# A graph-attention kernel for 32 batches on one core: the last two batches leave the loop's pattern for an end written out by hand

## The chip, the cores and the metric

The kernel runs on one core of a Trainium2 chip. The metric is the time of one execution in microseconds (us) on the device; lower is better.

## The reference, cut to what matters

x has 32 batches of 256 tokens by 384 features, adj is a 256 by 256 Boolean mask for each batch, and the four weights are 384 by 384. There are 6 heads of 64 features.

```
q, k, v = heads(x @ Wq + bq), heads(x @ Wk + bk), heads(x @ Wv + bv)
scores = einsum('bhqd,bhkd->bhqk', q, k) / sqrt(64)
probs = softmax(scores + where(adj, 0, -9e15), axis=-1)
ctx = einsum('bhqk,bhkd->bhqd', probs, v)
out = layernorm(x + ctx @ Wf + bf)          # eps 1e-5, no scale, no shift
```

All of it is float32.

## The kernel before

Every engine has its own program, written by hand, and the programs meet in semaphores. The work is cut by batch n (0 to 31) and staged in slots s. Slot s holds the scores and softmax of batch s, the projections q, k and v of batch s + 1, the output product of batch s - 2 and the context of batch s - 1; a batch's layer norm is finished in slot s + 3. Slots 4 to 27 are a hardware loop over pairs of slots, the others (0 to 3, and 28 to LAST = 34) are written out by `run`. In `slot`, `has(n)` leaves out what lies outside batches 0 to 31, so that slot 31 has no projections, and slots 32 to 34 hold nothing but the context, output products and layer norms that are left.

Float32 products are made of three products of rounded parts (`product3`, L225 to L232): high by high, low by high and high by low, 9 matmuls for a result of 128 by 384. Only the context product (`context`, L279 to L300) and one product at the start (`shift_product`, L324) use plain float32 operands.

What one batch n needs, in its order:

- TensorE: `scores` (36 matmuls, L277) into the six banks bank_s0 to bank_s5, one for each head.
- VectorE: `mask_scores` (L473), which reads a head's bank, adds the mask and writes `probs`; ScalarE: `exps` (L378) on it; VectorE: `invert` (L480), one over the row sums; GpSimd: `divide` (L604).
- The transposition of the probabilities, which the context product needs with the keys on the partitions: VectorE turns every 32 by 32 block in place (`turn_blocks`, L493, out `blocks`, two buffers by the parity of n), and the SyncE queue then moves the blocks to their partitions with 16 DMAs (`move_blocks`, L183 to L192, 96 KB each, into `probsT`, of which there is one buffer). The moves of batch n wait for the last `turn_blocks` and for the context of batch n - 1 (`c_mm[1]`), which reads `probsT`.
- TensorE: `context` (12 matmuls, which the trace shows as 24, L295) into bank_c; ScalarE `ctx_high` (L407) and VectorE `ctx_low` (L485) split it in two parts.
- TensorE: `out_product` (L302 to L318, 2 by 9 matmuls, listed at L231), row half j = 0 into bank_s5 and j = 1 into bank_s0; it waits for both parts of `ctx_low`.
- VectorE: `add_resid` (L504), `layer_norm` (L509 to L513), GpSimd `inv_std` (L610), VectorE `normalise` (L518), and a store of the whole batch by the SyncE queue (L180).

Every engine works strictly in its own order; what decides when something can start is the order written in `slot` and the wait ahead of it. SyncE's order in a slot is: loads, store of batch s - 3, moves of batch s. VectorE's order in slot 31 is: the six `mask_scores`, then `turn_blocks` mixed with `invert` and with the two `ctx_low` of batch 29. In the slots 31 to 33 TensorE has: scores(31), out_product(29), context(30); then out_product(30), context(31); then out_product(31).

Of the kernel before, what the change touches and what calls it, by code (L numbers as in the profile page):

```python
# [8 lines left out]
F32 = mybir.dt.float32  # L9
# [4 lines left out]
P = 128  # L14
B, T, H = 32, 256, 384
HEADS = 6
D = H // HEADS
# [10 lines left out]
LOOP = (4, 28)  # L28
LAST = B + 2

# [3 lines left out]

def build(nc, xT, x, adj, wq, wk, wv, wf, bias_cols, bf, out):
    with ExitStack() as ctx:
        def sb(name, shape, dt=F32):
            return ctx.enter_context(nc.sbuf_tensor(name, shape, dt))

        def pair(name, shape, dt=F32):  # L40
            return [sb(f"{name}{i}", shape, dt) for i in range(2)]
# [4 lines left out]
        def sem(name):  # L46
            return ctx.enter_context(nc.semaphore(name))
# [34 lines left out]

        probsT = sb("probsT", [P, J, QUADS, HEADS, J, BLOCK])
        ctx_hi = sb("ctx_hi", [P, C, T], F32R)
        ctx_lo = sb("ctx_lo", [P, C, T], F32R)
        y = pair("y", [P, J, H])
        stats = sb("stats", [P, J, 6])
# [10 lines left out]
        w_in = sems("w_in", len(PARTS))  # L98
        bcol_in, bf_in = sem("bcol_in"), sem("bf_in")
        xT_in, x_in, adj_arrived = sems("xT_in", 2), sems("x_in", 2), sems("adj_arrived", 2)  # L100
# [3 lines left out]
        zeros_done, half_done = sem("zeros_done"), sem("half_done")  # L104
        bv_rep_done, shift_mm, shift_done = sem("bv_rep_done"), sem("shift_mm"), sem("shift_done")

        s_mm, c_mm = sems("s_mm", HEADS), sems("c_mm", 2)
# [16 lines left out]
        def wait(engine, semaphore, batches, apart=False):  # L124
# [3 lines left out]
            if not isinstance(batches, int) or batches > 0:  # L128
                engine.wait_ge(semaphore, batches)

        def dmas(n, par):

            return n * 8 + (16 - 8 * par)
# [21 lines left out]
        def _(sp):  # L155
# [27 lines left out]
            def move_blocks(n, par):  # L183

                after = n + 1
                wait(sp, blocks_done, after, apart=True)
                wait(sp, c_mm[1], n)
                for i in range(QUADS):
                    for r in range(QUADS):
                        sp.dma_start(probsT[r * BLOCK:(r + 1) * BLOCK, :, i].rearrange("p k h j b -> p k (h j b)"),  # L190
                                     blocks[par][i * BLOCK:(i + 1) * BLOCK, :, r].rearrange("p k h j b -> p k (h j b)")
                                     ).then_inc(moved[par], 16)  # L192
# [24 lines left out]
            load_adj(1, 1)  # L217
            load_xT(2, 0)
            run(sp, slot)
            for par in range(2):  # L220
                sp.wait_ge(stored[par], 16 * (B // 2))

        @block.tensor
        def _(pe):
# [77 lines left out]
            def out_product(n, j):  # L302
                rows = slice(j * P, (j + 1) * P)
                if j == 0:
                    wait(pe, ctx_lo_done[0], n + 1)
                    wait(pe, ctx_lo_done[1], n + 1)

                    if has(n + 2):
                        wait(pe, masked[5], n + 3)
                elif has(n + 3):  # L310

                    wait(pe, qk_out_done[0], n + 4)
                else:
                    wait(pe, masked[0], B)
                product3(bank_s[(5, 0)[j]][:, 0:H],
                         lambda i: (ctx_hi[:, i, rows], w_hi["f"][:, i, :]),
                         lambda i: (ctx_hi[:, i, rows], w_lo["f"][:, i, :]),
                         lambda i: (ctx_lo[:, i, rows], w_hi["f"][:, i, :])).then_inc(o_mm[j], 1)  # L318
# [26 lines left out]
            def slot(s, par, after):  # L345
# [15 lines left out]
                if has(s - 1):  # L361
                    for c in range(C):
                        context(s - 1, c, 1 - par)

            opening()
            run(pe, slot)

        @block.scalar
        def _(act):
# [58 lines left out]
            def slot(s, par, after):  # L428
# [18 lines left out]
                if more:  # L447
# [3 lines left out]
                    for j in range(J):  # L451
                        copy_v(s + 1, j, 1 - par)

            opening()
            run(act, slot)

        @block.vector
        def _(dve):
# [39 lines left out]
            def add_resid(n, j, par):  # L498
                wait(dve, o_mm[j], n + 1)
                if j == 0:  # L500
                    wait(dve, resid_done, n + 1)
                    if not isinstance(n, int) or n >= 2:
                        dve.wait_ge(stored[par], dmas(n - 2, par))
                dve.tensor_tensor(y[par][:, j, :], bank_s[(5, 0)[j]][:, 0:H], resid[par][:, j, :], ALU.add  # L504
                                  ).then_inc(y_done[j], 1)
# [28 lines left out]
            def slot(s, par, after):  # L534
# [40 lines left out]
                if has(s - 2):  # L575
                    for j in range(J):
                        add_resid(s - 2, j, par)
                        layer_norm(s - 2, j, par)

            opening()  # L580
            run(dve, slot)

        @block.gpsimd
        def _(pool):
# [64 lines left out]
            low(5)  # L649
            run(pool, slot)  # L650


# [26 lines left out]
```

## Time and profile before

| | |
|---|---|
| median of 3 runs | 619.98 us (619.88 to 621.79) |
| the profiled execution | 620.09 us, of which its span is 618.3 us |
| TensorE busy (matmul) | 589.4 us, 95% of the span |
| TensorE's mean granted clock | 0.986 of full speed |
| ScalarE, VectorE, GpSimd busy | 403.8, 469.2 and 475.1 us |
| chain of waits: share of TensorE | 89% |

The span is the time between the first and the last thing that the profiler records. "Busy" counts instructions of an engine, not waits. The chain of waits follows the work back from the last instruction to what released it. A granted clock of 1.00 is 2.4 GHz, 0.50 is 1.2 GHz. By slices of the span TensorE is busy nine tenths or more from the second slice on to the 37th, and five tenths in each of the last three; the slices are 15.5 us long.

### The profile page before, as it was taken

The numbers are of one execution on the slowest core, as the hardware profiler recorded it, in microseconds if no ns is written. First come the engines' busy times: TensorE is split into PE (matmuls) and PEld (weight loads), VectorE is DVE, ScalarE is ACT, GpSimd is POOL, SyncE is SP. The second block draws the span as 40 slices with busy tenths as digits, with TensorE's granted clock in tenths as the row PEclk, the third lists the DMA queues.
The fourth block names the chain that finished last, engine by engine and source line by source line (L and its number), as shares of the span: only waits on it lengthen the run. The fifth ranks groups of instructions, "written<-read, shape, count | busy, mean of one in ns | idle before, by whom it ended". The sixth has DMA issues, their size and how long they took to land.

```text
span 618.3 us, 15133 instructions
## 1 busy us (share of the span) xinstructions
PE 589.4 (95%) x4818; PEld 537.1 (87%) x4818; DVE 469.2 (76%) x1576; ACT 403.8 (65%) x1222; POOL 475.1 (77%) x423
## 2 busy tenths in 40 slices
PE   8799999999999999999999999999999999999555
PEld 7789999999898999989899998989999899999543
DVE  3476777787878788787878878887887977778753
ACT  5787666678666667866666786666678666667400
POOL 1898788878788887878888787888978788897521
PEclk9999999999999999999999999999999999999788
DMA  7045556665556566656556655655666565556543
GB/s 251 31 98 148 143 159 158 165 160 153 147 156 157 156 164 161 155 145 156 157 157 163 163 151 146 159 157 156 163 169 148 148 156 154 163 134 155 138 117 102
DMA packets 70295, 93.07 MB, mean 151 GB/s; under 512 B 10496, under 2 KB 66176, under 8 KB 70272
## 3 DMA queue, kind: packets, MB, share of 16 engines
q1 hardware_dynamic: 70272, 92.78, 57.2%
q8 instruction: 12, 0.20, 0.1%
q14 instruction: 11, 0.09, 0.0%
HBM read 29.82 MB, written 12.58 MB: 69 GB/s over the span
## 4 chain that ended last, share of the span: by engine, by line
PE 89%; POOL 4%; SPq 2%; DVE 2%; DMA 1%; issue 1%; ACT 0%; POOLq 0%
PE bank_s L231 63%; PE bank_c L295 15%; PE bank_s L277 11%; SPq L190 2%; DMA wv_raw<-wv_dram 1%; POOL qk_lo L616 1%; POOL probs L604 1%; DVE probs L473 1%; POOL xT_lo L587 1%; POOL wf_lo L593 0%; POOL wv_lo L593 0%; DMA probsT<-blocks 0%; DVE blocks L493 0%; SPq L174 0%; DVE ctx_lo L485 0%
## 5 line engine op out<-in xcount | busy, mean ns | idle before, releaser
L604 POOL TENSOR_TENSOR probs<-probs,inv 128x512 f32<-128x512 f32 x192 | 195.9, 1041 | 93.9 <-DVE inv L480 93.9
L378 ACT ACTIVATE probs<-probs,least 128x256 f32<-128x256 f32 x384 | 190.8, 499 | 14.5 <-DVE least L473 14.4
L473 DVE CUSTOM_DVE_ANT_0 probs<-bank_s,mask 128x256 f32<-128x256 f32 x384 | 140.3, 414 | 38.6 <-PE bank_s L277 38.6
L493 DVE STREAM_TRANSPOSE blocks<-probs 128x512 f32<-128x512 f32 x192 | 133.7, 701 | 36.4 <-POOL probs L604 36.4
L616 POOL TENSOR_TENSOR qk_lo<-qk,qk_hi 128x512 fp32r<-128x512 f32 x96 | 128.6, 1353 | 12.3 <-ACT qk_hi L401 12.2
L414 ACT COPY v<-bank_s 128x384 f32<-128x384 f32 x64 | 27.6, 482 | 154.8 <-PE bank_c L295 151.4
L295 PE MATMUL bank_c<-probsT,v 128*64 128x256 f32 x768 | 92.1, 390 | 5.0 <-DMA probsT<-blocks 5.0
L231 PE MATMUL bank_s<-xT_hi,wq_hi 128*128 128x256 f32 x288 | 84.0, 293 | 4.0 <-POOL xT_lo L587 1.5
L295 PEld LDWEIGHTS bank_c<-probsT,v 128*64 128x64 f32 x768 | 53.3, 139 | 37.4 <-issue 9.6
L231 PE MATMUL bank_s<-xT_hi,wk_hi 128*128 128x256 f32 x288 | 80.8, 281 | 0.0
L231 PE MATMUL bank_s<-xT_lo,wk_hi 128*128 128x256 f32 x288 | 80.7, 280 | 0.0
L231 PE MATMUL bank_s<-xT_hi,wk_lo 128*128 128x256 f32 x288 | 80.7, 280 | 0.0
L231 PE MATMUL bank_s<-xT_lo,wq_hi 128*128 128x256 f32 x288 | 80.3, 280 | 0.0
L231 PE MATMUL bank_s<-xT_hi,wq_lo 128*128 128x256 f32 x288 | 80.3, 280 | 0.0
L231 PE MATMUL bank_s<-wf_hi,ctx_hi 128*128 128x384 f32 x192 | 66.2, 345 | 10.0 <-DVE ctx_lo L485 10.0
L378 ACT ACTIVATION_READ_ACCUMULATOR probs<-probs,least 128x1 f32 x384 | 72.1, 188 | 0.0
L231 PE MATMUL bank_s<-wv_lo,xT_hi 128*128 128x384 f32 x192 | 64.5, 338 | 3.0 <-POOL wv_lo L593 3.0
L231 PE MATMUL bank_s<-wf_lo,ctx_hi 128*128 128x384 f32 x192 | 65.9, 343 | 0.0
L231 PE MATMUL bank_s<-wf_hi,ctx_lo 128*128 128x384 f32 x192 | 65.9, 343 | 0.0
L231 PE MATMUL bank_s<-wv_hi,xT_hi 128*128 128x384 f32 x192 | 64.5, 337 | 0.0
L231 PE MATMUL bank_s<-wv_hi,xT_lo 128*128 128x384 f32 x192 | 64.4, 337 | 0.0
L598 POOL TENSOR_TENSOR resid<-resid,shift 128x768 f32<-128x768 f32 x32 | 59.0, 1845 | 6.0 <-DMA resid<-x_dram 5.9
(57 smaller groups left out, 1425.7 us busy)
## 6 DMA issues: line engine op xcount, KB each, us to landing
probsT<-blocks SPq DMA_DIRECT2D x512, 96.0 KB, 2.1
xT_raw<-xT_dram SPq DMA_DIRECT2D x32, 384.0 KB, 3.2
resid<-x_dram SPq DMA_DIRECT2D x32, 384.0 KB, 4.6
out_dram<-y SPq DMA_DIRECT2D x32, 384.0 KB, 5.0
adj_in<-adj_dram SPq DMA_DIRECT2D x32, 64.0 KB, 2.8
wv_raw<-wv_dram SPq DMA_DIRECT2D x1, 576.0 KB, 6.8
wf_raw<-wf_dram SPq DMA_DIRECT2D x1, 576.0 KB, 7.8
wq_raw<-wq_dram SPq DMA_DIRECT2D x1, 384.0 KB, 5.3
```

The lines of the kernel that those rows point to most:

```text
L190: sp.dma_start(probsT[r * BLOCK:(r + 1) * BLOCK, :, i].rearrange("p k h j b -> p k (h j b)"), blocks[par][i * BLOCK:(i + 1) * BLOCK, :, r] ...
L231: last = pe.matmul(o, *three[i](c), start=(n == 0), stop=(n == len(ops) - 1))
L277: last = pe.matmul(bank_s[2 * c + e][:, j * T:(j + 1) * T], a[rows, c, 0, cols], b[rows, c, 1, :], start=(i == 0), stop=(i == 2))
L295: last = pe.matmul(bank_c[e * D:(e + 1) * D, c * T:(c + 1) * T], v[par][:, kc, h * D:(h + 1) * D], probsT[:, kc, :, h].rearrange("p i j b ...
L378: e = act.activation(probs[:, h, j, :], probs[:, h, j, :], ACT.Exp, bias=least[:, h, j:j + 1], scale=-1.0, accum_out=total[:, h, j:j + 1])
L414: act.copy(v[par][:, j, :], bank_s[3 + j][:, 0:H]).then_inc(v_done[j], 1)
L473: m = dve.tensor_tensor_reduce(probs[:, h, j, :], bank_s[h][:, j * T:(j + 1) * T], mask[par][:, j, :], -SCALE, LEAST_START, ALU.add, ALU.m ...
L493: t = dve.transpose(blocks[par][:, :, :, h].rearrange("p k r j b -> p j (k r) b"), probs[:, h].rearrange("p j (m a) -> p j m a", a=BLOCK))
L587: pool.tensor_tensor(xT_lo[par][:], xT_raw[par][:], xT_hi[par][:].bitcast(F32), ALU.subtract).then_inc(x_lo_done, 1)
L598: pool.tensor_tensor(resid[par][:], resid[par][:], shift[:].unsqueeze(1).to_broadcast((P, J, H)), ALU.add).then_inc(resid_done, 1)
L604: pool.tensor_tensor(probs[:, h], probs[:, h], inv[:, h, :].unsqueeze(2).to_broadcast((P, J, T)), ALU.mult).then_inc(probs_done[h], 1)
L616: pool.tensor_tensor(qk_lo[:, c], qk[:, c], qk_hi[:, c].bitcast(F32), ALU.subtract).then_inc(qk_done[c], 1)
```

## The change

- Slots 0 to 30 are as before; slot 31 and the three behind it are replaced by a function `end` on each engine. Only two things within the slots change: the moves of batch 30 read `blocks[0]` and write `blocks[1]` (called `moved_late`) instead of `probsT`, and wait for the moves of batch 29 to have landed instead of for the context of batch 29; and one more DMA of 64 KB ahead of slot 0 loads an identity matrix.
- Batch 31 is transposed on TensorE: `turn_head` makes four 128 by 128 transposes for a head into a bank, and ScalarE copies the bank out (`head_out`) into the memory of `probsT`, seen as `turned`. VectorE's six `turn_blocks` and the 16 moves of batch 31 are gone.
- Batch 31's context goes to bank_s4 and bank_s5, and its two parts to the memory of `qk_hi` and `qk_lo`, so that it has not to wait for bank_c, `ctx_hi` and `ctx_lo`.
- The last three output products go to banks 0 and 1 (batches 29 and 30) and 2 and 3 (batch 31).
- VectorE's `ctx_low` of batch 29 stand between the `mask_scores` of batch 31, and ScalarE's `ctx_high` of batch 29 ahead of its `exps`. The store of batch 31 is made of two, one for each row half.

The diff, cut to its core:

```diff
@@ move_blocks, on SyncE
                 wait(sp, blocks_done, after, apart=True)
-                wait(sp, c_mm[1], n)
+                if isinstance(n, int) and n == B - 2:
+                    to = moved_late
+                    sp.wait_ge(moved[1 - par], moves(n - 1, 1 - par))
+                else:
+                    to = probsT
+                    wait(sp, c_mm[1], n)
@@ run
-            for s in range(LOOP[1], LAST + 1):
+            for s in range(LOOP[1], B - 1):
                 slot(s, s % 2, s + 1)
@@ on SyncE, behind run
+            n = B - 1
+            load_x(n - 1, 1 - n % 2)
+            store(n - 3, 1 - n % 2)
+            load_x(n, n % 2)
+            store(n - 2, n % 2)
+            store(n - 1, 1 - n % 2)
+            for j in range(J):
+                sp.wait_ge(normed[j], B)
+                sp.dma_start(out[n:n + 1].rearrange("b (j p) d -> p (b j) d", p=P)[:, j], y[n % 2][:, j]
+                             ).then_inc(stored[n % 2], 16)
@@ on TensorE
+            def turn_head(h, to):
+                pe.wait_ge(probs_done[h], B)
+                if h < 4:
+                    pe.wait_ge(masked[to], B)
+                else:
+                    pe.wait_ge(turned_out, h - 3)
+                for kc in range(J):
+                    for j in range(J):
+                        at = (kc * J + j) * P
+                        last = pe.transpose(bank_s[to][:, at:at + P], probs[:, h, j, kc * P:(kc + 1) * P], ident[:])
+                last.then_inc(turned_mm, 1)
...
+            def end():
+                n = B - 1
+                for c in range(C):
+                    scores(n, c)
+                for part in range(2):
+                    pe.wait_ge(ctx_lo_done[part], n - 1)
+                for j in range(J):
+                    pe.wait_ge(masked[j], B)
+                    late_product(n - 2, j, ctx_hi, ctx_lo)
+                pe.wait_ge(ident_in, 16)
+                for h in range(3):
+                    turn_head(h, 2 + h)
+                pe.wait_ge(moved[1 - n % 2], moves(n - 1, 1 - n % 2))
...
+                for c in range(C):
+                    late_context(c, bank_c[:, c * T:(c + 1) * T],
+                                 lambda kc, h: moved_late[:, kc, :, h].rearrange("p i j b -> p j i b"), v[1 - n % 2])
+                for h in range(3, HEADS):
+                    turn_head(h, (5, 2, 3)[h - 3])
...
+                for c in range(C):
+                    pe.wait_ge(turned_out, max(2 * c + 2, (3, 3, 4)[c]))
+                    late_context(c, bank_s[4][:, c * T:(c + 1) * T] if c < 2 else bank_s[5][:, 0:T],
+                                 lambda kc, h: turned[:, h, kc].rearrange("p j t -> p (j t)"), v[n % 2])
+                for part in range(2):
+                    pe.wait_ge(ctx_lo_done[part], n)
+                for j in range(J):
+                    pe.wait_ge(y_done[j], n - 1)
+                    late_product(n - 1, j, ctx_hi, ctx_lo)
+                for part in range(2):
+                    pe.wait_ge(ctx_lo_done[part], B)
+                for j in range(J):
+                    pe.wait_ge(turned_out, 5 + j)
+                    late_product(n, j, late_hi, late_lo)
@@ on ScalarE
+            def head_out(h, at):
+                act.wait_ge(turned_mm, h + 1)
+                act.wait_ge(c_mm[1], B - 2)
+                act.copy(turned[:, h].rearrange("p k j t -> p (k j t)"), bank_s[at][:]).then_inc(turned_out, 1)
...
+            def end():
+                n = B - 1
+                for part in range(2):
+                    ctx_high(n - 2, part)
+                for h in range(HEADS):
+                    exps(n, h)
+                for h in range(3):
+                    head_out(h, 2 + h)
+                for part in range(2):
+                    ctx_high(n - 1, part)
+                for h in range(3, HEADS):
+                    head_out(h, (5, 2, 3)[h - 3])
+                for part in range(2):
+                    late_ctx_high(part)
```

GpSimd's `end` holds, in this order: add_shift(29), the six `divide` of batch 31, inv_std(29), add_shift(30), add_shift(31), inv_std(30), inv_std(31).

Three places show how the instructions move. The first is TensorE from behind the scores of batch 31 on. Before (the rest of each product and the last one left out; v0 and v1 are the two buffers of v):

```order
L231 MATMUL bank_s5<-wf_hi,ctx_hi 128x384 [waits masked5,ctx_lo_done1,ctx_lo_done0]
L231 MATMUL bank_s0<-wf_hi,ctx_hi 128x384 [waits masked0]
L295 MATMUL bank_c<-probsT,v0 64x256 [waits v_done1,ctx_lo_done0,v_done0,moved0]
L231 MATMUL bank_s5<-wf_hi,ctx_hi 128x384 [waits ctx_lo_done1,ctx_lo_done0]
L295 MATMUL bank_c<-probsT,v1 64x256 [waits v_done1,ctx_lo_done0,v_done0,moved1]
```

The same place on TensorE in the change; of each group the first instruction stands, and each L409 row stands for four transposes:

```order
L261 MATMUL bank_s0<-wf_hi,ctx_hi 128x384 [waits masked0,ctx_lo_done1,ctx_lo_done0]
L409 MATMUL bank_s2<-ident,probs 128x128 [waits masked2,probs_done0,ident_in]
L409 MATMUL bank_s3<-ident,probs 128x128 [waits masked3,probs_done1]
L409 MATMUL bank_s4<-ident,probs 128x128 [waits masked4,probs_done2]
L416 MATMUL bank_c<-blocks1,v0 64x256 [waits v_done1,v_done0,moved0]
L409 MATMUL bank_s5<-ident,probs 128x128 [waits masked5,probs_done3]
L409 MATMUL bank_s2<-ident,probs 128x128 [waits turned_out,probs_done4]
L409 MATMUL bank_s3<-ident,probs 128x128 [waits turned_out,probs_done5]
L416 MATMUL bank_s4<-probsT,v1 64x256 [waits turned_out,v_done1,v_done0]
L416 MATMUL bank_s5<-probsT,v1 64x256 [waits turned_out]
L261 MATMUL bank_s0<-wf_hi,ctx_hi 128x384 [waits y_done0,ctx_lo_done1,ctx_lo_done0]
L261 MATMUL bank_s2<-wf_hi,qk_hi 128x384 [waits turned_out,ctx_lo_done1,ctx_lo_done0]
```

Both contexts now stand ahead of the output product of batch 30, and the one of batch 31 no longer waits for moves.

The second place is VectorE in the softmax of batch 31, before (L493 is `turn_blocks`, L485 `ctx_low` of batch 29, L480 `invert`):

```order
L473 ISA probs,least<-bank_s,mask 128x256 [waits s_mm5]
L493 STREAM_TRANSPOSE blocks<-probs 128x2x8x32 [waits moved1,probs_done0]
L480 RECIPROCAL inv<-total 128x2 [waits exp_done2]
L493 STREAM_TRANSPOSE blocks<-probs 128x2x8x32 [waits probs_done1]
L485 TENSOR_TENSOR ctx_lo<-bank_c,ctx_hi 128x512 [waits ctx_hi_done0]
```

and in the change:

```order
L598 ISA probs,least<-bank_s,mask 128x256 [waits s_mm1]
L610 TENSOR_TENSOR ctx_lo<-bank_c,ctx_hi 128x512 [waits ctx_hi_done0]
L598 ISA probs,least<-bank_s,mask 128x256 [waits s_mm2]
L605 RECIPROCAL inv<-total 128x2 [waits exp_done0]
L610 TENSOR_TENSOR ctx_lo<-bank_c,ctx_hi 128x256 [waits ctx_hi_done1]
L598 ISA probs,least<-bank_s,mask 128x256 [waits s_mm3]
```

The two `ctx_low` move from behind the sixth head's mask to behind the second and the third head's.

The third place is VectorE at the very end of the change, from the last part of batch 30's layer norm on:

```order
L638 TENSOR_SCALAR var_eps<-mean_var 128x1 [waits mean_done1]
L643 TENSOR_SCALAR y<-y,mean_var,rstd 128x384 [waits rstd_done0]
L643 TENSOR_SCALAR y<-y,mean_var,rstd 128x384 [waits rstd_done1]
L629 TENSOR_TENSOR y<-bank_s,resid 128x384 [waits stored1,resid_done,o_mm0]
L634 BN_STATS stats<-y 128x6 [waits y_done0]
```

The residual of batch 31 stands behind both `normalise` of batch 30, in the order of the slots before.

## Rows read from the trace of the kernel before

**Rows 1.** The page's chain that ended last, by engine

```profile
PE 89%; POOL 4%; SPq 2%; DVE 2%; DMA 1%; issue 1%; ACT 0%; POOLq 0%
```

**Rows 2.** Timeline, TensorE: start us, us, then instruction, [idle before <-releaser]

```profile
570.60 2.81 PE L295 MATMUL bank_c<-probsT,v 128*64 128x256 f32 x24
...
582.03 0.66 PE L231 MATMUL bank_s<-wf_hi,ctx_hi 128*128 128x384 f32 x1 [6.21 <-DVE ctx_lo L485]
...
586.65 0.51 PE L231 MATMUL bank_s<-wf_hi,ctx_lo 128*128 128x384 f32 x1
...
593.14 0.41 PE L231 MATMUL bank_s<-wf_hi,ctx_hi 128*128 128x384 f32 x1 [2.71 <-DVE ctx_lo L485]
...
603.12 4.95 PE L295 MATMUL bank_c<-probsT,v 128*64 128x256 f32 x24 [5.04 <-DMA probsT<-blocks]
609.10 0.41 PE L231 MATMUL bank_s<-wf_hi,ctx_hi 128*128 128x384 f32 x1 [1.03 <-DVE ctx_lo L485]
...
612.12 0.34 PE L231 MATMUL bank_s<-wf_hi,ctx_lo 128*128 128x384 f32 x1
```

**Rows 3.** Timeline, SyncE's queue: moves of batches 30 and 31

```profile
573.50 10.19 SPq L190 DMA_DIRECT2D probsT<-blocks  x16
...
590.51 11.00 SPq L190 DMA_DIRECT2D probsT<-blocks  x16
```

**Rows 4.** Moves alone (a view by tile): from issue to landing

```profile
DMA to landing us min/median/max: 2.1/2.1/4.0
```

**Rows 5.** Timeline, VectorE

```profile
567.34 0.71 DVE L493 STREAM_TRANSPOSE blocks<-probs 128x512 f32<-128x512 f32 x1 [0.28 <-POOL probs L604]
...
574.35 0.42 DVE L473 CUSTOM_DVE_ANT_0 probs<-bank_s,mask 128x256 f32<-128x256 f32 x1 [1.68 <-PE bank_s L277]
...
575.04 0.42 DVE L473 CUSTOM_DVE_ANT_0 probs<-bank_s,mask 128x256 f32<-128x256 f32 x1
...
576.81 0.16 DVE L480 RECIPROCAL inv<-total 128x2 f32<-128x2 f32 x1
...
580.29 0.65 DVE L485 TENSOR_TENSOR ctx_lo<-bank_c,ctx_hi 128x512 fp32r<-128x512 f32 x1
...
581.54 0.38 DVE L485 TENSOR_TENSOR ctx_lo<-bank_c,ctx_hi 128x256 fp32r<-128x256 f32 x1
...
590.11 1.95 DVE L518 TENSOR_SCALAR y<-y,mean_var,rstd 128x384 f32<-128x384 f32 x1 [0.44 <-POOL rstd L610]
...
610.93 0.56 DVE L504 TENSOR_TENSOR y<-bank_s,resid 128x384 f32<-128x384 f32 x1 [1.98 <-PE bank_s L231]
...
612.50 0.56 DVE L504 TENSOR_TENSOR y<-bank_s,resid 128x384 f32<-128x384 f32 x1
...
614.88 0.48 DVE L518 TENSOR_SCALAR y<-y,mean_var,rstd 128x384 f32<-128x384 f32 x1 [0.44 <-POOL rstd L610]
```

**Rows 6.** Timeline, ScalarE

```profile
573.51 0.86 ACT L414 COPY v<-bank_s 128x384 f32<-128x384 f32 x2 [5.43 <-PE bank_c L295]
575.16 0.51 ACT L378 ACTIVATE probs<-probs,least 128x256 f32<-128x256 f32 x1 [0.79 <-DVE least L473]
...
578.13 0.56 ACT L407 CAST ctx_hi<-bank_c 128x512 fp32r<-128x512 f32 x1
```

**Rows 7.** Timeline, GpSimd: divisions of three heads, then add_shift

```profile
581.09 3.04 POOL L604 TENSOR_TENSOR probs<-probs,inv 128x512 f32<-128x512 f32 x3 [0.21 <-DVE inv L480]
...
590.05 1.80 POOL L598 TENSOR_TENSOR resid<-resid,shift 128x768 f32<-128x768 f32 x1
```

**Rows 8.** By stretch: us, busy PE, PEld, DVE, ACT, POOL; PEclk, DMA share, GB/s

```profile
550.00:575.80 25.80, 25.80 (x226) 22.76 (x224) 18.80 (x68) 13.26 (x43) 19.82 (x18) 1.00 0.48 128
...
582.00:587.00 5.00, 4.97 (x16) 5.00 (x17) 3.63 (x8) 0.00 (x0) 2.20 (x4) 0.50 0.69 174
...
594.00:597.00 3.00, 3.00 (x11) 3.00 (x10) 1.12 (x2) 0.00 (x0) 0.00 (x0) 0.50 0.49 114
```

**Rows 9.** Timeline, TensorE: the plain float32 product near the start

```profile
33.60 2.10 PE L324 MATMUL bank_c<-wf_raw,bv_rep 128*128 128x384 f32 x6
```

More of the change, by code:

```diff
@@ L129, in wait, with y_bank @@
                 engine.wait_ge(semaphore, batches)
+        def y_bank(n, j):
+            late = isinstance(n, int) and n >= B - 3
+            return bank_s[(2 * (n == B - 1), 2 * (n == B - 1) + 1)[j] if late else (5, 0)[j]]
         def dmas(n, par):
@@ L218, in _ @@
             load_xT(2, 0)
+            sp.dma_start(ident[:], eye).then_inc(ident_in, 16)
             run(sp, slot)
-            for par in range(2):
-                sp.wait_ge(stored[par], 16 * (B // 2))
+            n = B - 1
[8 more added lines that the diff above has]
+                             ).then_inc(stored[n % 2], 16)
+            sp.wait_ge(stored[0], 16 * (B // 2))
+            sp.wait_ge(stored[1], 16 * (B // 2) + 16)
         @block.tensor
@@ L306, in out_product @@
                     wait(pe, ctx_lo_done[1], n + 1)
-                    if has(n + 2):
-                        wait(pe, masked[5], n + 3)
-                elif has(n + 3):
+                    wait(pe, masked[5], n + 3)
+                else:
                     wait(pe, qk_out_done[0], n + 4)
-                else:
-                    wait(pe, masked[0], B)
-                product3(bank_s[(5, 0)[j]][:, 0:H],
+                product3(y_bank(n, j)[:, 0:H],
                          lambda i: (ctx_hi[:, i, rows], w_hi["f"][:, i, :]),
@@ L365, in _ @@
             opening()
             run(pe, slot)
+            end()
         @block.scalar
@@ L578, in slot, with late_ctx_low, end @@
                         layer_norm(s - 2, j, par)
+            def late_ctx_low(part):
+                dve.wait_ge(ctx_hi_done[part], B)
+                cs, there = (slice(0, 2), bank_s[4][:]) if part == 0 else (slice(2, 3), bank_s[5][:, 0:T])
+                dve.tensor_tensor(late_lo[:, cs, :], there.rearrange("p (c t) -> p c t", t=T),
+                                  late_hi[:, cs, :].bitcast(F32), ALU.subtract).then_inc(ctx_lo_done[part], 1)
+            def end():
+                n = B - 1
+                par, old = n % 2, 1 - n % 2
+                dve.wait_ge(mask_done, B)
+                normalise(n - 3, 0, old)
+                mask_scores(B, 0, par)
+                mask_scores(B, 1, par)
+                ctx_low(n - 2, 0)
+                mask_scores(B, 2, par)
+                invert(n, 0)
+                ctx_low(n - 2, 1)
+                mask_scores(B, 3, par)
+                invert(n, 1)
+                normalise(n - 3, 1, old)
+                mask_scores(B, 4, par)
+                invert(n, 2)
+                mask_scores(B, 5, par)
+                invert(n, 3)
+                add_resid(n - 2, 0, par)
+                invert(n, 4)
+                layer_norm(n - 2, 0, par)
+                invert(n, 5)
+                add_resid(n - 2, 1, par)
+                layer_norm(n - 2, 1, par)
+                for part in range(2):
+                    ctx_low(n - 1, part)
+                for j in range(J):
+                    normalise(n - 2, j, par)
+                for part in range(2):
+                    late_ctx_low(part)
+                for j in range(J):
+                    add_resid(n - 1, j, old)
+                    layer_norm(n - 1, j, old)
+                for j in range(J):
+                    normalise(n - 1, j, old)
+                for j in range(J):
+                    add_resid(n, j, par)
+                    layer_norm(n, j, par)
+                for j in range(J):
+                    normalise(n, j, par)
             opening()
             run(dve, slot)
+            end()
         @block.gpsimd
@@ L650, in _ @@
             run(pool, slot)
+            n = B - 1
+            add_shift(n - 2, n % 2)
+            for h in range(HEADS):
+                divide(n, h)
+            for j in range(J):
+                inv_std(n - 2, j)
+            add_shift(n - 1, 1 - n % 2)
+            add_shift(n, n % 2)
+            for m in (n - 1, n):
+                for j in range(J):
+                    inv_std(m, j)
 _SHAPE = (B, T, H)
@@ L669 @@
         "bf": np.asarray(L0_gnn_bf).reshape(1, H),
+        "eye": np.eye(P, dtype=np.float32),
     }
```

38 lines of the change are left out of this document (33 added, 5 removed).

## The prediction

> **What bounds the kernel now.** I read the page first, then the timelines of the last 50 us, engine by engine. In the chain that ended last TensorE has 89% [rows 1], and it is busy without a gap until 575.8 us [rows 8]. All that comes before is left as it is by the change, so the question is only what happens between 575.8 and 618.3 us. There TensorE's timeline shows the work of three slots with waits between [rows 2]: 6.21 us for `ctx_low` of batch 29, 2.71 us for `ctx_low` of batch 30, 5.04 us for the moves of batch 31, 1.03 us for `ctx_low` of batch 31. The idle time also costs clock: 582 to 587 us and 594 to 597 us run at 0.50 (1.2 GHz) right behind two of the waits [rows 8], and the context of batch 31 takes 4.95 us where the one of batch 29 took 2.81 [rows 2]. The SyncE queue explains the longest: the moves of batch 30 are issued from 573.50 on, when the context of batch 29 is done, although their last block was turned at 568.05 [rows 3, 5]; those of batch 31 are issued from 590.51 to 601.51, behind the context of batch 30 [rows 3].
>
> **When TensorE can go on behind the scores.** The masks start at 574.35 and cost 0.69 us a head (574.35 to 575.04) [rows 5]. Now `ctx_low` part 0 stands behind two heads, part 1 behind a third head and one `invert`. ScalarE's `ctx_high` of batch 29 fits ahead of its first exponential: its v copies end at 574.37, the exponential begins at 575.16, and the two casts last 0.56 us and less [rows 6]. An instruction of VectorE begins some 0.07 us before the last one's end (two masks of 0.42 take 0.69), so `invert` (0.16) and the two `ctx_low` (0.65 and 0.38) add 0.09, 0.58 and 0.31: VectorE gives 574.35 + 3 x 0.69 + 0.98 = 577.4 instead of 581.92 [rows 5]. TensorE is idle 575.8 to 577.4, that is 1.6 us instead of 6.2.
>
> **TensorE's queue from 577.4 on.** Prices at full clock: an output product of 18 matmuls 3.2 us (609.10 to 612.12, and one pitch of 0.17); at half clock 0.33 us a matmul (582.03 to 586.65 for 14), so 5.9 us; a context 2.8 us or 4.95 us [rows 2]. The change adds 24 transposes. No row shows one. From below: a matmul of three-part products with fresh 128 by 128 weights follows the last one by 0.17 us for 384 columns, and for 128 columns a third of that is 0.06 us, in all 1.4 us [rows 2]. From above: plain float32 operands at L324 are done as two instructions each, (2.10 - 0.49) / 5 = 0.32 us apart for 384 columns, thus 2 x 0.107 = 0.21 us for 128 columns and 5.1 us in all [rows 9]. I take 0.117 us, 2.8 us in all: near the single pass of the first row, since a transpose has nothing to split, but with each set of weights used for 128 columns only, so that loading them will not hide fully.
>
> The Trainium skill ("TensorE: Matmul & The Clock Gate", Terms) says that trn2's transpose mode makes float32 four times faster; a quarter of 5.1 us would be 1.3 us, and the sum below 1.5 us smaller. No row here shows it.
>
> The order then gives: product 29 577.4 to 580.6; heads 0 to 2 turned by 582.0; context 30 to 584.9 (with 0.1 us for the change of form); heads 3 to 5 by 586.3; context 31 to 589.1; product 30 to 592.3, product 31 to 595.5. What has to be there in time:
> - The moves of batch 30 start at 568.2 instead of 573.50, behind the landing of batch 29's; 10.2 us of issue and 2.1 us of landing make 580.5 to 581, ahead of 582.0 [rows 3, 4]. TensorE then waits for nothing from DMA. If the landing takes 4.0 us [rows 4], the wait is 0.5 us.
> - Probabilities: GpSimd needs 1.0 us a head [rows 7]. With `invert` at 577.1, 578.2, 579.3, 580.1, 580.7 and 581.9, heads 0 to 2 are divided by 580.4, heads 3 to 5 by 583.4; each is needed later.
> - ScalarE's exponentials end at 581.3, six heads of 0.98 us from 575.16 on with 0.3 us for the fourth and fifth masks that come late; then six `head_out` of 0.6 us, the price of a cast of the same size [rows 6]: three by 583.2 and, behind `ctx_high` of batch 30 at 585.5, three by 587.4. The third part of context 31, which needs the last, starts at 588.2. The 3.6 us of copies lie beside TensorE's work.
> - `normalise` of batch 29 will meet GpSimd's `add_shift`, as at 590.11, where it took 1.95 instead of 0.48 us [rows 5, 7]. VectorE has until 592 for the `ctx_low` of batch 31, so this costs nothing.
>
> Freed and off the path: six `turn_blocks` of 0.7 us, 16 DMAs of the last moves (11.0 us of issue, 2.1 us to landing) [rows 3, 4, 5]. The identity's 64 KB at the start cost nothing: SyncE is waiting there. The new banks cost nothing either, 0 and 1 being masked at 575.7.
>
> **The last piece is VectorE's, not TensorE's.** From `add_resid` j = 0 to the end of the second `normalise` a batch takes 615.36 - 610.93 = 4.43 us [rows 5]. Batch 30's first half is ready at 589.1 + 1.6 + 0.2 = 590.9, so its block ends at 595.3, and batch 31's `add_resid`, whose product half is there at 594.1, has to stand behind it: 595.3 + 4.43 = 599.8. Behind that come 618.3 - 615.36 = 2.9 us of store and end; the second half alone is 192 instead of 384 KB, which I put at 0.2 us less. Span 602.5 us, 15.8 less than 618.3. The profiled execution took 620.09 us, 1.8 more than its span: 604.3, and the median stands 0.1 lower than that execution, so **604.2 us**. The sum with 1.4 us of transposes is 602.8, with 5.1 us 606.5. The forecast's own range is 602.3 to 606.6.
>
> **The rivals.**
> - *The clock falls for a stretch.* For it: after 6.2 and 2.7 us of idleness it fell [rows 2, 8]; 1.6 us are left, and short transposes with waits between may not keep it up. Against: from 577.4 on the order leaves no gap. The low stretches of rows 8 are 3 and 5 us long, and half of one is lost: 1.5 to 2.5 us, or 4 us for both, so 605.7 to 608.2. Chance 0.20.
>
> The Trainium skill ("TensorE: Matmul & The Clock Gate", Part 4) says that transpose mode does not count as busy for the clock gate; this speaks for this rival, as two groups of transposes stand right before the contexts. No row here shows it.
>
> - *The moves of batch 30 are still late.* If something else than the context holds the queue until 573.5, they land at 573.50 + 10.19 + 2.1 = 585.8 [rows 3, 4], context 30 starts 3.7 us later, and the time is 607.9. Against: in SyncE's order only a load and a store stand between them and the moves of batch 29, and both wait for things of the slot before. Chance 0.05.
> - *Slower: the clock falls in the first gap and stays low.* All of TensorE's work from 577.4 then is at half clock: 3 x 5.9 + 2 x 4.95 + 24 x 0.43 (twice 0.21) = 37.9 us, ending at 615.3, and half a batch of VectorE (618.3 - 612.46 = 5.8 us) [rows 2, 5] makes 621.1, thus 622.9 us. It takes both the dear transposes and a clock that never returns; with the cheap ones (24 x 0.12 = 2.9 us) the time is 615.5, still faster, so the slow price of a transpose is the point from which it decides. Against: behind 582 and 594 the clock came back after 5 and 3 us of matmuls [rows 8]. Chance 0.03.
> - *The change does nothing:* that the end hangs on something that the order keeps. Against: every wait of rows 2 has lost its releaser. Chance 0.01.
>
> **How the numbers follow.** Forecast 0.71 (602.3 to 606.6), clock 0.20, moves 0.05, slower 0.03, nothing 0.01. The range 602.0 to 608.0 holds the first three nearly whole; the rest is for what I have not seen. 0.3%, about what a measurement of this kernel tells from no change, is 1.9 us: faster 0.96, within 0.01, slower 0.03.
>
> **What the profile after would show.** Right: TensorE idle 1.6 us behind the scores, and no wait over 0.5 us until the last product; the moves issued from 568 on; granted clock 1.00 from 575 to 595; 24 to 48 rows for the transposes at a pitch near 0.12 us; VectorE without a gap from 591 to 599, but for GpSimd's root. The prediction is wrong if TensorE waits for `turned_out` (ScalarE is then the bound), if the clock shows 0.50 behind 578, or if the last `add_resid` does not follow `normalise` of batch 30 at once.

## The result and the profile after

The changed kernel takes 605.7 us (median of 4 runs, 604.26 to 607.62), beside 619.93 us of the kernel before (619.08 to 621.79): ratio 0.9757, 95% interval 0.9735 to 0.9779, faster by 2.4%. The forecast was 604.2 us, range 602.0 to 608.0. A second set of 5 runs of the same program gave 603.96 us and 0.9749 (0.9727 to 0.977).

TensorE's timeline of the changed kernel, from the context of batch 29 on; columns as in rows 2 ("product 29" below is short for the output product of batch 29, and so on):

```profile
572.14 2.81 PE L325 MATMUL bank_c<-probsT,v 128*64 128x256 f32 x24
574.88 0.39 PE L307 MATMUL bank_s<-qk_hi 64*128 64x256 f32 x2
...
579.14 0.41 PE L261 MATMUL bank_s<-wf_hi,ctx_hi 128*128 128x384 f32 x1 [1.79 <-issue]
...
582.34 1.47 PE L409 MATMUL bank_s<-ident,probs 128*128 128x128 f32 x12
583.75 2.81 PE L416 MATMUL bank_c<-blocks,v 128*64 128x256 f32 x24
586.49 1.53 PE L409 MATMUL bank_s<-ident,probs 128*128 128x128 f32 x12
587.95 2.81 PE L416 MATMUL bank_s<-probsT,v 128*64 128x256 f32 x24
590.69 0.45 PE L261 MATMUL bank_s<-wf_hi,ctx_hi 128*128 128x384 f32 x1
...
596.95 0.34 PE L261 MATMUL bank_s<-wf_hi,qk_lo 128*128 128x384 f32 x1
```

Of the four waits of [rows 2] one is left, 1.79 us behind the scores. From 579.14 to 597.29 us TensorE runs without a stop; both contexts take 2.81 us, where the last took 4.95. By stretch (columns as in rows 8):

```profile
18.90:22.10 3.20, 3.20 (x13) 2.76 (x11) 0.00 (x0) 0.48 (x1) 0.56 (x1) 0.50 0.02 5
...
577.40:579.00 1.60, 0.00 (x0) 0.00 (x0) 1.60 (x8) 1.60 (x7) 0.20 (x1) 1.00 0.58 138
579.20:597.00 17.80, 17.80 (x126) 15.16 (x126) 13.79 (x43) 8.78 (x25) 11.82 (x12) 1.00 0.36 108
```

The granted clock is 1.00 from the scores to the last product, in the idle stretch too. But it is 0.50 from 18.9 to 22.1 us, in the opening; such a time at half clock is called a low stretch below. The profiled execution of the kernel before had none there. The first scores of batch 31 start at 574.88 us, 1.54 us later than before (573.34), though nothing of the slots was meant to change. Most of this is lost in the opening: the plain product of [rows 9] starts at 34.78 instead of 33.60 us.

```profile
18.28 0.97 PE L261 MATMUL bank_s<-wv_lo,xT_hi 128*128 128x384 f32 x3 [3.04 <-POOL wv_lo L766]
...
34.78 2.10 PE L351 MATMUL bank_c<-wf_raw,bv_rep 128*128 128x384 f32 x6
```

The other 0.36 us come between 34.78 us and the scores, where the clock shows no low stretch.

SyncE's queue; the moves of batch 30 are issued from 569.99 instead of 573.50 [rows 3], which counted from the first scores is 4.89 us ahead instead of 0.16 behind:

```profile
569.99 10.22 SPq L209 DMA_DIRECT2D blocks<-blocks  x16
...
600.36 1.27 SPq L248 DMA_DIRECT2D out_dram<-y  x2
```

VectorE; the rows from 592.58 us on answer to the last three of [rows 5]:

```profile
578.64 0.40 DVE L610 TENSOR_TENSOR ctx_lo<-bank_c,ctx_hi 128x256 fp32r<-128x256 f32 x1
...
587.35 2.66 DVE L643 TENSOR_SCALAR y<-y,mean_var,rstd 128x384 f32<-128x384 f32 x2
...
592.58 0.56 DVE L629 TENSOR_TENSOR y<-bank_s,resid 128x384 f32<-128x384 f32 x1 [0.95 <-PE bank_s L261]
...
596.54 0.48 DVE L643 TENSOR_SCALAR y<-y,mean_var,rstd 128x384 f32<-128x384 f32 x1 [0.44 <-POOL rstd L783]
596.93 0.55 DVE L629 TENSOR_TENSOR y<-bank_s,resid 128x384 f32<-128x384 f32 x1
...
598.40 0.55 DVE L629 TENSOR_TENSOR y<-bank_s,resid 128x384 f32<-128x384 f32 x1
...
600.77 0.48 DVE L643 TENSOR_SCALAR y<-y,mean_var,rstd 128x384 f32<-128x384 f32 x1 [0.44 <-POOL rstd L783]
```

The second `ctx_low` of batch 29 ends at 579.04 us, and product 29 starts 0.10 us behind it, as before (581.92 and 582.03); TensorE's own row names no releaser. The first half of batch 31's product is there at about 595.7 us (its last matmul starts at 595.36), but VectorE takes it up at 596.93, behind both `normalise` of batch 30.

**The measure used below.** Since the opening varies, the end is measured from the start of the first score matmul of batch 31 to the end of the span: 618.3 - 573.34 = 45.0 us before, 603.6 - 574.88 = 28.7 us in the change. The end gave 16.2 us; 1.5 us were lost ahead of it.

The two timelines of TensorE say where the 16.2 us come from. Its waits fall from 14.99 to 1.79 us, which gives 13.2. Matmuls that ran wholly or in part at half clock run at full clock: product 29 takes 3.20 instead of 5.59 us, product 30 3.26 instead of 4.94, the context of batch 31 2.74 instead of 4.95 (to the start of product 30), with some hundredths elsewhere 6.4 us. Against this stand 2.9 us for the transposes, and 0.5 us more behind TensorE's last matmul (6.31 instead of 5.84 us).

### The profile page after: what moved, and what is told of

Same layout as the page of the kernel before. It is cut to its first block, busy times and chain, and to the rows that moved or that the text cites. A ratio compares the mean times of both kernels' runs of the same rounds, so it can differ in the third digit from the quotient of the medians.

```text
span 603.6 us, 15173 instructions
## 1 busy us (share of the span) xinstructions
PE 587.4 (97%) x4842; PEld 536.3 (89%) x4842; DVE 465.4 (77%) x1570; ACT 407.1 (67%) x1228; POOL 475.1 (79%) x423
## 4 chain that ended last, share of the span: by engine, by line
PE 92%; POOL 4%; DVE 1%; DMA 1%; issue 1%; SPq 0%; ACT 0%; POOLq 0%
PE bank_s L261 65%; PE bank_c L325 14%; PE bank_s L307 12%; DMA wv_raw<-wv_dram 1%; POOL qk_lo L789 1%; POOL probs L777 1%; POOL xT_lo L760 1%; PE bank_s L409 0%; PE bank_s L416 0%; PE bank_c L416 0%; POOL wf_lo L766 0%; POOL wv_lo L766 0%; SPq L187 0%; DVE stats L634 0%; DVE y L629 0%
## 5 line engine op out<-in xcount | busy, mean ns | idle before, releaser
L618 DVE STREAM_TRANSPOSE blocks<-probs 128x512 f32<-128x512 f32 x186 | 129.6, 701 | 35.7 <-POOL probs L777 35.7
L325 PE MATMUL bank_c<-probsT,v 128*64 128x256 f32 x720 | 84.3, 383 | 0.0
L325 PEld LDWEIGHTS bank_c<-probsT,v 128*64 128x64 f32 x720 | 49.0, 137 | 29.2 <-issue 7.5
L261 PE MATMUL bank_s<-wf_hi,ctx_hi 128*128 128x384 f32 x186 | 62.4, 335 | 1.8 <-issue 1.8
L261 PEld LDWEIGHTS bank_s<-xT_hi,wq_hi 128*128 128x128 f32 x288 | 54.1, 189 | 9.4 <-issue 6.1
L261 PE MATMUL bank_s<-wf_hi,ctx_lo 128*128 128x384 f32 x186 | 62.3, 335 | 0.0
L261 PE MATMUL bank_s<-wf_lo,ctx_hi 128*128 128x384 f32 x186 | 62.2, 334 | 0.0
```

Of the source, the lines that this page charges most:

```text
L261: last = pe.matmul(o, *three[i](c), start=(n == 0), stop=(n == len(ops) - 1))
L325: last = pe.matmul(bank_c[e * D:(e + 1) * D, c * T:(c + 1) * T], v[par][:, kc, h * D:(h + 1) * D], probsT[:, kc, :, h].rearrange("p i j b ...
L618: t = dve.transpose(blocks[par][:, :, :, h].rearrange("p k r j b -> p j (k r) b"), probs[:, h].rearrange("p j (m a) -> p j m a", a=BLOCK))
```

## The experiments

Two theories on what carried the gain: the end is one queue on TensorE, which each of the edited waits opens, at full clock (the forecast); or one of the parts was hidden anyway. And two on the 1.5 us: a chance of the clock, or the identity's load. Ratios are to the kernel before, run on the same chip; its medians there were 620.07 us (e1 to e4), 621.29 (e5 to e8) and 621.03 (e9 to e11).

| run | median us | ratio (95% interval) | first scores us | end us |
|---|---|---|---|---|
| e1_after_again | 603.96 | 0.9749 (0.9727 to 0.977) | 572.84 | 28.8 |
| e2_ident_late | 605.45 | 0.9756 (0.974 to 0.9771) | 573.97 | 30.3 |
| e3_moves_wait | 608.09 | 0.9804 (0.9781 to 0.9827) | 572.18 | 34.6 |
| e4_low_late | 609.18 | 0.9808 (0.9789 to 0.9827) | 574.87 | 32.8 |
| e5_plain_turn | 608.04 | 0.9801 (0.9774 to 0.9828) | 574.27 | 31.5 |
| e6_turn_six | 619.4 | one execution | 574.20 | 43.4 |
| e7_low_early | 604.61 | 0.9735 (0.9711 to 0.9759) | 573.64 | 27.9 |
| e8_early_tail | 603.53 | 0.9716 (0.9696 to 0.9737) | 576.52 | 27.4 |
| e9_fill_opening | 604.3 | 0.9738 (0.9718 to 0.9758) | 573.76 | 28.7 |
| e10_old_banks | 610.29 | 0.9827 (0.981 to 0.9845) | 575.25 | 32.9 |
| e11_fill_early_tail | 603.03 | 0.971 (0.9692 to 0.9727) | 573.89 | 27.3 |

The end is that of one execution for each row, and takes in whatever low stretch fell into it; the ratios are of all executions. No run brings back the moves of batch 31 or the old order of contexts and products. That the waits of 2.71, 5.04 and 1.03 us went by these two is read from the timelines, not shown by undoing them.

**e1, the changed kernel again.**

> The changed kernel once more, as the control of this set. Theory (the end alone is faster): from the first score matmul of batch 31 to the end of the span 28.7 us as in the first profile (before: 45.0 us), ratio 0.974 to 0.978. What differs from run to run is the opening, where a stretch at half clock comes or not (first profile of the changed kernel: 18.9 to 22.1 us at 0.50, none in that of before). Rival (the identity's load delays the opening): the first scores of batch 31 start again 1.5 us later than before's 573.3 us.

The end is 28.8 us again, and with no low stretch in the opening the first scores start at 572.84 us. The same program thus starts its end 2.04 us apart in two executions. It also loads the identity, so the rival fails here already.

**e2, the identity loaded late.**

```diff
-            sp.dma_start(ident[:], eye).then_inc(ident_in, 16)
             run(sp, slot)
+            sp.dma_start(ident[:], eye).then_inc(ident_in, 16)
```

> The 64 KB of the identity are loaded behind the loop's slots instead of in the opening. Theory (the delay of 1.5 us in the first profile is a chance low stretch of the clock): no difference from the control beyond 0.2%, and a low stretch may be there or not. Rival (the load costs the opening): 1.2 to 1.5 us less than the control, first scores of batch 31 at 573.3 us, ratio 0.2% lower.

Median and ratio are no better than the control's. Without the early load a low stretch is in the opening all the same (the first row below; it ends inside the window): the load is not the cause. The second row is a find, 0.50 in the midst of product 29:

```profile
19.10:23.80 4.70, 4.70 (x33) 0.64 0.01 3
579.90:583.00 3.10, 3.10 (x12) 0.50 0.70 150
```

The columns are us, TensorE busy, clock, DMA share, GB/s. Here 1.78 us of idleness behind the scores were followed by a low stretch, where the same gap in the change and in e1 was not. It made this end 30.3 instead of 28.8 us.

**e3, the moves of batch 30 wait for the context of batch 29 again.**

```diff
                     sp.wait_ge(moved[1 - par], moves(n - 1, 1 - par))
+                    sp.wait_ge(c_mm[1], n)
```

> The moves of batch 30 wait for the context of batch 29 again, as before the change; all else as in the change. Theory (these moves bound the second context now): issue 5 us later (575 instead of 570.0), landing at 587.3, TensorE waits some 3.5 us ahead of context 30, end 3.5 us later, or 5 to 6 if the clock falls behind the wait. Rival (the moves were hidden anyway, as before, where the context of batch 30 waited for nothing): no difference.

TensorE then waits for the landing:

```profile
579.67 1.47 PE L410 MATMUL bank_s<-ident,probs 128*128 128x128 f32 x12
584.14 5.39 PE L417 MATMUL bank_c<-blocks,v 128*64 128x256 f32 x24 [3.00 <-DMA blocks<-blocks]
589.46 1.80 PE L410 MATMUL bank_s<-ident,probs 128*128 128x128 f32 x12
```

Behind the 3.00 us of waiting the context takes 5.39 us instead of 2.81, and the end is 5.9 us longer: 3.0 us of wait, 2.6 us of context at half clock and 0.3 us of transposes. That is one execution: by the ratios e3 is 3.4 us longer than the control, and its one run with a mean granted clock of 0.999 took 607.27 us beside the control's two with 0.999, 603.77 and 603.96 us. So the wait costs some 3 us where the clock stays up, and half clock comes on top in some executions only. Before the change this transfer was hidden, as the product of batch 29 was later than it; once that product is early, the moves have to be too.

**e4, both `ctx_low` of batch 29 behind the sixth mask.**

```diff
                 mask_scores(B, 1, par)
-                ctx_low(n - 2, 0)
                 mask_scores(B, 2, par)
...
-                ctx_low(n - 2, 1)
...
                 mask_scores(B, 5, par)
+                ctx_low(n - 2, 0)
+                ctx_low(n - 2, 1)
```

> VectorE does both ctx_low of batch 29 behind the sixth mask of batch 31, as before the change; all else as in the change. Theory (this wait opens TensorE's queue): product 29 starts 2.3 us later, idle gap 4 us instead of 1.8; the end 2.3 us later, or 4 to 5 us if 4 us of idleness bring a low stretch of 3 to 5 us. Rival (the heads to be turned bound the queue): less than 1 us.

```profile
581.92 0.66 PE L261 MATMUL bank_s<-wf_hi,ctx_hi 128*128 128x384 f32 x1 [4.56 <-DVE ctx_lo L610]
582.38 0.52 PE L261 MATMUL bank_s<-wf_lo,ctx_hi 128*128 128x384 f32 x1
```

Product 29 starts 7.05 us behind the first scores instead of 4.26, and its matmuls stand 0.32 us or more apart at first, which is half clock. The end is 4.1 us longer: 2.8 us of wait and 1.3 us of clock.

**e10, the product of batch 29 in banks 5 and 0.** The waits that the old banks need on what shares them are added.

```diff
-            return bank_s[(2 * (n == B - 1), 2 * (n == B - 1) + 1)[j] if late else (5, 0)[j]]
+            return bank_s[(2 * (n == B - 1), 2 * (n == B - 1) + 1)[j] if late and n > B - 3 else (5, 0)[j]]
...
-                    pe.wait_ge(masked[j], B)
+                    pe.wait_ge(masked[(5, 0)[j]], B)
                     late_product(n - 2, j, ctx_hi, ctx_lo)
...
+                pe.wait_ge(y_done[0], n - 1)
                 for h in range(3, HEADS):
...
-                    pe.wait_ge(y_done[j], n - 1)
+                    pe.wait_ge(y_done[J - 1], n - 1)
```

> The output product of batch 29 goes to banks 5 and 0 as before the change, so that it waits for the sixth mask; all else as in the change. Theory (banks 0 and 1 let it start between the masks): product 29 starts at the sixth mask's end, 2.4 us later; the end 2.4 us later, or 4 us with a low stretch behind the longer wait; ratio 0.979 to 0.982. Rival (the heads to be turned or the moves bound what follows): under 1 us.

```profile
582.13 0.66 PE L261 MATMUL bank_s<-wf_hi,ctx_hi 128*128 128x384 f32 x1 [4.40 <-DVE least L599]
```

The releaser is now the sixth mask, and the end is 4.1 us longer. So e4 and e10 cost the same in these two executions (3.7 and 4.8 us more than the control by the ratios, with overlapping intervals). Each restores the wait for the masks: product 29 starts 7.05 and 6.88 us behind the first scores. The earlier `ctx_low` and the free banks are worth their 4 us only together, and their prices do not add; no run undoes both, but the later of the two waits would decide.

**e5 and e6, what a transpose costs.** e5 makes plain products with the identity, e6 each transpose six times.

```diff
-                        last = pe.transpose(bank_s[to][:, at:at + P], probs[:, h, j, kc * P:(kc + 1) * P], ident[:])
+                        last = pe.matmul(bank_s[to][:, at:at + P], probs[:, h, j, kc * P:(kc + 1) * P], ident[:],
+                                         start=True, stop=True)
```

> The 24 transposes of batch 31 are made as plain float32 products with the identity instead of in transpose mode (48 instructions in the trace). Theory (transpose mode spares the second pass and more): 0.21 us for each 128x128 tile instead of 0.117, so each group of 12 takes 2.6 us instead of 1.4, and the end comes 2.3 us later (ratio 0.978 to 0.981). Rival (the pitch of 0.117 us is set by loading fresh weights): twice as many loads, 2.8 us for a group and the end 2.8 us later. Rival (ScalarE's copies bound): less than 1 us.

```diff
-                for kc in range(J):
+                for kc in [0, 1] * 6:
```

> Every transpose of batch 31 is made six times (144 instead of 24; nothing is left out). Theory (transposes keep the clock up as other matmuls do): granted clock 1.00 through both groups of 8.5 us, 0.117 us each, the end 14 us later, span 616 us. Rival (transpose mode does not count as busy for the clock): 0.50 some us into the first group of 72 and through the second, pitch 0.11 to 0.23 us, context 30 at 5 us instead of 2.8; span over 620 us.

The first group of e5 and both groups of e6, in TensorE's timelines:

```profile
581.74 2.84 PE L409 MATMUL bank_s<-ident,probs 128*128 128x128 f32 x24
584.51 2.81 PE L417 MATMUL bank_c<-blocks,v 128*64 128x256 f32 x24
```

```profile
583.24 8.02 PE L409 MATMUL bank_s<-ident,probs 128*128 128x128 f32 x72
...
593.94 8.08 PE L409 MATMUL bank_s<-ident,probs 128*128 128x128 f32 x72
```

In e5 a tile is two instructions instead of one, a group takes 2.77 us (581.74 to 584.51) instead of 1.41 (582.34 to 583.75), and the end is 2.8 us longer. The pitch, the time from one start to the next, hardly changes. One instruction lasts 0.27 us, so it is (2.84 - 0.27) / 23 = 0.112 us in e5 and (8.02 - 0.27) / 71 = 0.109 us in e6.

The 2.8 us are the number of the first rival (fresh weights), but they do not speak for it against the columns. The plain product of [rows 9] took 0.32 us for 384 columns, which is 0.107 us for 128, and 24 of these are 2.57 us, the theory's 2.6. The other 0.2 us are 24 times 0.005 us and some 0.1 us for the change from transposes to the context, which the theory had left out. So the columns alone, at the pace of plain float32, account for both pitches within 5%. A limit of nearly the same size from the loading of weights is not excluded: no run has fewer than 128 columns behind such weights. What transpose mode spares is the second instruction.

The clock through the two groups of e6 is:

```profile
583.30:591.20 7.90, 7.90 (x74) 1.00 0.31 106
594.00:602.00 8.00, 8.00 (x75) 1.00 0.14 51
```

It stays at 1.00 (2.4 GHz) through 8 us of nothing but transposes, twice, and the end is 14.7 us longer, of which 13.1 us are 120 more transposes; the rest is a low stretch of this execution in product 29 (0.53 from 578.4 to 582.0), ahead of all transposes. The rule of the Trainium skill ("TensorE: Matmul & The Clock Gate", Part 4), that transpose mode does not count as busy for the clock gate, does not hold for these float32 transposes.

**e7 and e8, two better orders on VectorE.** e7 puts both `ctx_low` of batch 29 behind the first mask; e8 also puts batch 31's first half between the two `normalise` of batch 30.

```diff
                 mask_scores(B, 0, par)
+                ctx_low(n - 2, 0)
+                ctx_low(n - 2, 1)
                 mask_scores(B, 1, par)
...
                 for j in range(J):
                     normalise(n - 1, j, old)
-                for j in range(J):
                     add_resid(n, j, par)
                     layer_norm(n, j, par)
```

> VectorE does both ctx_low of batch 29 behind the first mask of batch 31 (in the change: one behind the second, one behind the third). Theory (this wait opens TensorE's queue, and the heads have slack): product 29 starts 1.5 us earlier, TensorE idle 0.3 us instead of 1.8, context 30 then waits for the moves' landing for 0 to 0.3 us; the end 1.2 to 1.5 us earlier, ratio 0.972 to 0.974. Rival (the masks and exponentials, now 0.9 us later for heads 1 to 5, bound the turned heads): no gain or up to 0.9 us slower than the change.

> As e7, and batch 31's first add_resid and layer norm stand between the two normalise of batch 30. Theory (VectorE's tail stands behind GpSimd's root of batch 30): another 0.45 us off the last add_resid, so the end 1.7 to 1.9 us earlier than the change; ratio 0.971 to 0.973. Rival (TensorE's last product bounds, not VectorE): no more than e7.

```profile
576.47 0.41 PE L261 MATMUL bank_s<-wf_hi,ctx_hi 128*128 128x384 f32 x1 [0.35 <-issue]
...
579.67 1.09 PE L409 MATMUL bank_s<-ident,probs 128*128 128x128 f32 x8
581.10 0.66 PE L409 MATMUL bank_s<-ident,probs 128*128 128x128 f32 x4 [0.34 <-POOL probs L777]
```

In e7 product 29 starts 2.83 us behind the first scores instead of 4.26, but of these 1.4 us only 0.9 arrive at the end. TensorE now waits for the third head, which GpSimd divides later, as the rival said in kind: the first group takes 2.02 us (579.67 to 581.69) instead of 1.41, and the slack was smaller than I took it for. In time the gain of e7 is not shown, as its ratio lies 0.0014 from the control's, inside the intervals. e8 gives another 0.5 us at the end, as expected. Its ratio, 0.9716, is below the control's 0.9749, though the intervals overlap.

**e9 and e11, the opening.** 24 matmuls of zeros into a free bank fill TensorE's wait for `wv_lo`; e11 has this and e8's orders.

```diff
+                for i in range(24):
+                    pe.matmul(bank_s[5][:, 0:T], zeros[:, 0:P], zeros[:], start=True, stop=True)
                 project_v(0, 0, 0, gates=[(w_hi_done, 5), (x_lo_done, 1), (vf_lo_done, 1)])
```

> The changed kernel with 24 matmuls of zeros (2.6 us) ahead of the v projection of batch 0, where TensorE otherwise waits 3 us for wv_lo; nothing else. Theory (the low stretch of 3.4 to 6.8 us at 18 to 25 us, seen in six of ten profiles, comes from this wait): no 0.50 before 40 us, first scores of batch 31 at 572.2 to 573.6 us, median 1 us lower than the change and the runs closer together; ratio 0.972 to 0.974. Rival (the low stretch has another cause, or the filler itself delays the v projection): it stays, or the time rises by up to 2.6 us.

> The orders of e8 and the filler of e9 together. Theory: the two gains add, 1.3 us in the end and 1 us in the opening; first scores of batch 31 at 572.2 to 573.6, then 27.4 us to the end of the span, median 602 us, ratio 0.970 to 0.971. Rival (the opening's gain is taken back somewhere in the loop): as e8, 0.9716.

Of eleven profiles without the filler (before, after, e1 to e8, e10) seven have a low stretch between 17 and 26 us; the two with it have none there. But e9 has one earlier, with TensorE busy for 2.53 of 2.80 us, behind idle gaps of 1.23 and 0.25 us (first row; the second is the stretch that was filled):

```profile
7.70:10.50 2.80, 2.53 (x12) 0.50 1.08 302
14.50:25.00 10.50, 9.54 (x89) 1.00 0.04 8
```

In the eleven profiles the wait for `wv_lo` was 3.00 to 3.15 us long in the seven with a low stretch (3.04 in the change, shown above) and 2.80 to 2.96 us in the four without, here the kernel before:

```profile
18.56 0.79 PE L231 MATMUL bank_s<-wv_lo,xT_hi 128*128 128x384 f32 x3 [2.96 <-POOL wv_lo L593]
```

The length of this wait and the stretch go together here, though the length of a gap alone does not decide: 2.71 us at the end of the kernel before [rows 2, 8] and 1.8 us in e2 were enough. This wait also lies in the second of the page's slices, in which TensorE is busy seven tenths and not nine.

So the first scores came at 573.76 and 573.89 us, no earlier than the 572.2 to 573.6 of the four profiles that had no low stretch there without it. A gain of the filler in time is not shown: e9's ratio lies 0.001 from the control's, e11's 0.0006 from e8's, both far inside the intervals. e11 is the fastest version, 603.03 us (602.45 to 603.86).

## Why the prediction held, point by point

- *The work ahead of the end is left as it is.* This missed in a way that I had not thought of. The first scores were 1.5 us later in the profile; e1 and e2 show that neither the edit nor the identity's load does this. The profiles without a low stretch in the opening have their first scores at 572.2 to 573.9 us (e11 among them), those with one of 3.4 us at 574.0 to 575.3, those with 6.8 us at 574.3 and 576.5. The profile of the kernel before has none, and my sum took that for certain. How much of it is the opening shows at the start of the plain product of [rows 9]: 33.1 to 33.8 us in the six profiles with no low stretch between 17 and 26 us, 34.4 to 35.1 in those with one of 3.4 us, 35.2 and 36.2 in those with 6.8. From there to the first scores it is 539.1 to 540.6 us in all thirteen, at full clock; this scatter of 1.5 us stays open. The profiled execution shows the account: 605.45 us against the sum's 604.3, 1.5 us more ahead of the end and 0.4 less in it, so that the total missed by less than the opening. The two medians of the change, 605.7 and 603.96 us, lie on either side of the forecast.
- *VectorE releases product 29.* Forecast 4.1 us behind the first scores (577.4 - 573.34), measured 4.26. Undone in e4: 4.1 us.
- *Free banks.* The prediction says only that using them costs nothing, which held. It does not say that the earlier `ctx_low` is worth nothing without them: with the old banks (e10) the end is 4.1 us longer.
- *Price of a transpose.* I took 2.8 us for the 24, and they took 1.41 + 1.46 = 2.87 us. That the number came out so near is in part luck, as no run shows my reason, weights whose loading does not hide. The pitch is 0.109 us (e6), nearly the 0.107 us of 128 columns of plain float32, and about 0.1 us for each group goes to the change to the context. The lower bound of 0.06 us took the pace of the three-part products, which the transposes do not reach. The upper bound of 0.21 us was near the truth for plain products, two instructions of 0.112 us each (e5).
- *The fourfold speed of transpose mode.* A quarter of 0.21 us, by the Trainium skill ("TensorE: Matmul & The Clock Gate", Terms), would be an estimated 0.05 us a tile. Here a tile takes 0.109 us, half of the plain product's 0.22, since it is one instruction instead of two.
- *TensorE's queue without waits.* Forecast: product 30 starts 15.8 us behind the first scores. Measured: 590.69 - 574.88 = 15.8. The moves were issued from 569.99 - 1.54 = 568.45 us on the clock of the kernel before, forecast 568.2. They were in time, and e3 shows that they had to be.
- *VectorE's tail.* Its block was forecast at 4.43 us and took 601.25 - 596.93 = 4.32; e8 shows that its order costs 0.5 us. What stands behind it I put at 2.7 us, and it is 603.6 - 601.25 = 2.35, probably since half of batch 31 is stored before; no run tests this.
- *`normalise` against GpSimd.* It came as said, 2.66 us for the two of batch 29 (587.35, above), beside GpSimd's `add_shift` from 586.07 to 589.79, and cost nothing. The Trainium skill ("SBUF — State Buffer", Who interferes with whom) has this as an exclusive lock on a port pair of both engines; the rows agree.
- *The rivals.* The clock one is real but rarer than always: in the seven profiles with the change's gap of 1.8 us (after, e1, e2, e3, e5, e6, e9) it came in two, for 1.5 us. There it began behind the gap and ahead of every transpose, so the transposes did not bring it. In these two the clock shows 0.50 behind 578 us, which I had named as a sign of being wrong; the sum for the end holds only for executions without it. The late moves, the slow end and the idle change did not come.

## What to carry to other kernels

Where an engine's waits stand in a row, undo them one at a time: parts that open the same wait have one price between them (e4, e10), and a transfer that was hidden turns into the bound once what hid it is early (e3). An idle gap costs itself and, in some executions, half of a low stretch behind it. So measure a change at the end of a kernel from a landmark at its start, and let the range take in what the opening draws.

## What was not expected of the hardware

- An idle gap of 1.8 us in front of the same product was followed by half clock in two of seven executions. In the opening a gap of 3.00 to 3.15 us had a low stretch in or behind it in all of seven profiles, one of 2.80 to 2.96 us in none of four. No run sets the length of a gap on purpose, so what decides it stays open.
- A float32 instruction with 128 columns follows the last one by 0.109 us in transpose mode and by 0.112 us in plain mode. A turned tile is one such instruction and a plain one two, so it costs half, not a quarter.
